# One tile of each chunk fetched by SyncE, row by row, in a two-layer graph network

### What does this kernel compute?

```python
# layer 0: graph attention, 4 heads of 32
xl = (x @ W_lin.T).reshape(N, H, C)
ef = (edge_attr @ W_edge.T).reshape(-1, H, C)
x_j = xl[src]
x_i = xl[dst]
alpha = (x_i * att_src).sum(-1) + (x_j * att_dst).sum(-1) + (ef * att_edge).sum(-1)
alpha = leaky_relu(alpha, 0.2)
e = exp(alpha - segment_max(alpha, dst)[dst])
alpha = e / (segment_sum(e, dst)[dst] + 1e-16)
out = segment_sum(x_j * alpha[..., None], dst).reshape(N, H * C) + bias + x
out = elu(layernorm(out) * ln_gamma + ln_beta)
x = layernorm(x + out)
# layer 1: 8 heads of 16
alpha = sum(q[dst] * w * k[src], axis=-1) / sqrt(16) * cutoff
x = layernorm(x + segment_sum(alpha[..., None] * v[src], dst).reshape(N, 128))
```

### Which lines change?

For the chunks 1 to 16 GpSimd leaves out tile 75. SyncE fetches its 128 rows, each with a DMA of its own from `x_table` to its partition of the ring: six behind the loads of each of the 12 groups, and the other 56 behind the load for `finish`. The row numbers come to SBUF once, and SyncE loads up to 24 of them into registers at a time. VectorE waits for both parts of the rows ahead of L981. SyncE's loop over the groups of a chunk is unrolled. The counts that GpSimd waits for follow.

```diff
+FETCHED = LAST_TILES - 1
+FETCH_A_GROUP = 6
...
-        def chunk(s):
+        row_regs = [sp.alloc_register(f"sp_row0{u}") for u in range(4 * FETCH_A_GROUP)]
+
+        def load_indices(s, first_row, rows):
+            sp.reg_load(row_regs[:rows], k["fetched_idx"][0:1, bass.DynSlice(s * P - P + first_row, rows)])
+
+        def fetch(s, t, u):
+            row = sp.snap(row_regs[u], min_val=0, max_val=NODES - 1)
+            sp.dma_start(x_rows[t:t + 1, bass.DynSlice(s % 2 * CHUNK_TILES + FETCHED, 1), :].rearrange("p o w -> p (o w)"),
+                         k["x_table"][bass.DynSlice(row, 1), :]).then_inc(fetched[0 if t < FIRST_ROWS else 1], 16)
+
+        def group_loads(s, v, group, start, u):
+            sp.wait_ge(dst_used, 2 * v + u + 1)
+            sp.dma_start(dst_all[u], k["dst_row"][0:1, bass.DynSlice((s * CHUNK_GROUPS + group) * GP, GP)]
+                         .to_broadcast([P, GP])).then_inc(dst_in[u], 16)
+            sp.wait_ge(scores_added, 2 * v + u + 1)
+            sp.dma_start(ai_win[:, group * (ROWS + HEADS0):group * (ROWS + HEADS0) + HEADS0],
+                         k["ai_table"][bass.DynSlice(start, WIN), :, :].rearrange("n s h -> (n s) h")).then_inc(ai_in[u], 16)
+
+        def chunk(s, fetching):
 
             sp.wait_ge(runs_used, s + 1)
             sp.dma_start(runs_dst, k["dst_runs"][bass.DynSlice(s, 1), :, :].rearrange("o p n -> (o p) n"))\
               .then_inc(runs_in, 16)
             with sp.Fori(0, passes) as r:
-                with sp.Fori(0, HALF // 2) as i:
+                for i in range(HALF // 2):
+                    if fetching:
+                        load_indices(s, 4 * i * FETCH_A_GROUP, 4 * FETCH_A_GROUP)
                     for e in range(2):
                         v = sp.snap(visit)
-                        first_group = s * CHUNK_GROUPS + 4 * i + 2 * e
+                        group = 4 * i + 2 * e
                         sp.wait_ge(ea_used, v + 1)
-                        sp.dma_start(ea_pair[e], k["ea_turned"][bass.DynSlice(first_group, 2), :, :]
+                        sp.dma_start(ea_pair[e], k["ea_turned"][bass.DynSlice(s * CHUNK_GROUPS + group, 2), :, :]
                                      .rearrange("g p e -> p g e")).then_inc(ea_in[e], 16)
-                        starts = window_starts(sp, regs, k["base_sb"], first_group, r)
+                        starts = window_starts(sp, regs, k["base_sb"], s * CHUNK_GROUPS + group, r)
                         for u in range(2):
-                            sp.wait_ge(dst_used, 2 * v + u + 1)
-                            sp.dma_start(dst_all[u], k["dst_row"][0:1, bass.DynSlice((first_group + u) * GP, GP)]
-                                         .to_broadcast([P, GP])).then_inc(dst_in[u], 16)
-                            sp.wait_ge(scores_added, 2 * v + u + 1)
-                            sp.dma_start(ai_win[:, bass.DynSlice((4 * i + 2 * e + u) * (ROWS + HEADS0), HEADS0)],
-                                         k["ai_table"][bass.DynSlice(starts[u], WIN), :, :].rearrange("n s h -> (n s) h"))\
-                              .then_inc(ai_in[u], 16)
+                            group_loads(s, v, group + u, starts[u], u)
+                            if fetching and i == e == u == 0:
+                                wait_here(sp, dve_to_pe, STEPS * s - STEPS + 1, sp_gate)
+                            if fetching:
+                                for n in range(FETCH_A_GROUP):
+                                    fetch(s, (group + u) * FETCH_A_GROUP + n, (2 * e + u) * FETCH_A_GROUP + n)
                         sp.reg_add(visit, visit, 1)
+
+        def fetch_rest(s):
+            for first in range(FIRST_ROWS, P, len(row_regs)):
+                rows = min(len(row_regs), P - first)
+                load_indices(s, first, rows)
+                for u in range(rows):
+                    fetch(s, first + u, u)
 
         sp.wait_ge(zeros_set, 1)
         sp.wait_ge(k["ai_out"], 16)
-        chunk(0)
+        chunk(0, False)
+        sp.wait_ge(k["fetched_idx_in"], 16)
         with sp.Fori(1, CHUNKS) as s:
             next_indices(s)
-            chunk(s)
+            chunk(s, True)
             finish(s - 1)
+            fetch_rest(s)
         finish(CHUNKS - 1, FIN_LAST)
 
...
-        ALL = 16 * CHUNK_TILES
-        RAW = 16 * RAW_TILES
+        FIRST = 16 * (CHUNK_TILES - RAW_TILES)
+        ALL = 16 * (CHUNK_TILES - 1)
 
...
             for t in range(RAW_TILES if first else 0, tiles):
+                if t == FETCHED and not first:
+                    continue
                 if t >= 8 and t % 4 == 0 and not first:
                     follow(t, s)
                 pool.indirect_dma_start(x_rows[:, h * CHUNK_TILES + t, :], None, k["x_table"],
...
         with pool.Fori(0, PAIRS) as i:
-            chunk(1, 2 * i + 1, CHUNK_TILES, ALL * (i + 1) - RAW)
+            chunk(1, 2 * i + 1, CHUNK_TILES, FIRST + ALL * i)
             chunk(0, 2 * i + 2, CHUNK_TILES, ALL * (i + 1))
-        chunk(1, CHUNKS - 2, CHUNK_TILES, ALL * (PAIRS + 1) - RAW)
+        chunk(1, CHUNKS - 2, CHUNK_TILES, FIRST + ALL * PAIRS)
         chunk(0, CHUNKS - 1, LAST_TILES, ALL * (PAIRS + 1))
-        pool.wait_ge(gathered[0], ALL * (PAIRS + 1) + 16 * LAST_TILES - RAW)
+        pool.wait_ge(gathered[0], FIRST + ALL * PAIRS + 16 * (LAST_TILES - 1))
...
+        fetch_due = [counter(dve, f"dve_fetch_due0{i}") for i in range(2)]
+        CREDIT = 16
+        for due in fetch_due:
+            dve.reg_add(due, due, CREDIT)
...
         def maxima(s):
 
+            for i in range(2):
+                wait_here(dve, fetched[i], dve.snap(fetch_due[i]), dve_gate)
             dve.wait_ge(chunk_ready, s + 1)
             dve.tensor_tensor(out=score.rearrange("p h t -> p t h"), in0=score.rearrange("p h t -> p t h"),
                               in1=x_rows[:, bass.DynSlice((s % 2) * CHUNK_TILES, CHUNK_TILES), MROW:XROW],
@@ -1148,12 +1191,14 @@
...
+                dve.reg_add(fetch_due[0], fetch_due[0], 16 * FIRST_ROWS)
                 pair(0, True)
                 with dve.Fori(1, CHUNK_GROUPS // 2) as g:
                     pair(g, False)
                 dve.drain()
                 add(1, dve.snap(before, min_val=0, max_val=NODES), 2 * dve.snap(c_visit) - 1)
                 next_pass()
+            dve.reg_add(fetch_due[1], fetch_due[1], 16 * (P - FIRST_ROWS))
             dve.drain().then_inc(rows_released, 1)
```

More of the change, by code:

```diff
@@ L97, in wait_here, with program @@
     eng.sem_inc(gate, 1)
-def program(nc, xT, xpad, src_idx0, src_tile, dst_tile, dst_row, dst_runs, base_rep, last_rep, base_row,
+def program(nc, xT, xpad, src_idx0, fetched_src, src_tile, dst_tile, dst_row, dst_runs, base_rep, last_rep, base_row,
             ea_turned, ea, ew, w_linT, w_lin, att, w_edge, att_edge, wqkvT, rows, fin_row, ident, iota, node_of, own_tile, sel, sel_heads, fold,
@@ L131, in program @@
     idx1 = den_cols[:, 0:GROUPS1 * GROUP].bitcast(I32)
+    fetched_idx = den_cols[32:33, 0:(CHUNKS - 1) * P].bitcast(I32)
     we_att = sb("we_att", [P, GROUP * HEADS0])
@@ L191, in program @@
     first_idx_in = S("first_idx_in")
+    fetched_idx_in = S("fetched_idx_in")
     raw_in = S("raw_in")
@@ L213, in prepare_sync @@
         sp.dma_start(idx0[1], src_idx0[1, :, :]).then_inc(idx0_in, 16)
+        sp.dma_start(fetched_idx, fetched_src).then_inc(fetched_idx_in, 16)
         sp.wait_ge(ones_set, 1)
@@ L333, in program @@
         x_table=x_table, ai_table=ai_table, q_table=q_table, kv_table=kv_table, xpad=xpad,
-        ai_out=ai_out, src_idx0=src_idx0, src_tile=src_tile, dst_row=dst_row, dst_runs=dst_runs, ea_turned=ea_turned,
+        ai_out=ai_out, src_idx0=src_idx0, fetched_idx=fetched_idx, fetched_idx_in=fetched_idx_in, src_tile=src_tile, dst_row=dst_row, dst_runs=dst_runs, ea_turned=ea_turned,
         ea=ea, ew=ew, x1_table=x1_table, fin_sb=fin_sb, rows_sb=rows_sb, w_sb=w_sb, out=out, ident_sb=ident_sb, iota_sb=iota_sb,
@@ L468, in layer0 @@
     gathered = [S(f"gathered{i}") for i in range(2)]
+    fetched = [S(f"fetched{i}") for i in range(2)]
+    FIRST_ROWS = CHUNK_GROUPS * FETCH_A_GROUP
     chunk_ready = S("chunk_ready")
@@ L931, in on_vector @@
         for credit, n in ((rows_released, 2), (ea_used, 2), (dst_used, 2), (scores_added, 2), (runs_used, 1),
-                          (summed, 2), (x_fin_used, 1), (fin_written, 1), (q_part_copied, 1)):
+                          *((part, CREDIT) for part in fetched), (summed, 2), (x_fin_used, 1), (fin_written, 1), (q_part_copied, 1)):
             dve.sem_inc(credit, n)
@@ L1716 @@
         "src_tile": src_p[:slots1].reshape(GROUPS1 * GROUP, P).T,
+        "fetched_src": src_p.reshape(TILES0, P)[FETCHED::CHUNK_TILES][1:].reshape(1, -1),
         "dst_tile": dst_p.reshape(TILES0, P).T,
```

### What does the profiler show before the change?

One profiled execution on the slowest core, in us unless ns is written; L12 is line 12 of the kernel. 1 busy time (PEld: TensorE's weight loads), 2 busy tenths in 40 slices (PEclk: granted clock), 3 DMA queues, 4 the chain that ended last, 5 costly groups with the idle time before them and its releaser, 6 DMA issues.

```text
span 5017.9 us, 43409 instructions
## 1 busy us (share of the span) xinstructions
PE 2060.7 (41%) x10559; PEld 1712.1 (34%) x10559; DVE 2555.8 (51%) x4266; ACT 252.0 (5%) x644; POOL 3050.9 (61%) x3231
## 2 busy tenths in 40 slices
PE   2344444434444444454433333333333433433434
PEld 1233333323333332333323333333333333333333
DVE  1244444444444444445455556555556556555555
ACT  0000000000000000000010000000000000000000
POOL 6266666666666666666626666666666666666664
PEclk6566666666666666666665555555555555555555
DMA  5233443333344333434425555555555555555554
GB/s 136 76 102 104 114 115 104 101 92 110 105 114 115 106 99 97 117 93 116 116 82 186 188 178 188 190 177 185 189 177 189 190 177 189 189 176 186 189 178 133
DMA packets 359060, 710.61 MB, mean 142 GB/s; under 512 B 128675, under 2 KB 215972, under 8 KB 345828
## 3 DMA queue, kind: packets, MB, share of 16 engines
q0 software_dynamic: 128960, 323.63, 23.5%
q1 hardware_dynamic: 184200, 355.51, 21.0%
q10 hardware_dynamic: 45852, 30.97, 2.0%
HBM read 682.05 MB, written 27.79 MB: 141 GB/s over the span
## 4 chain that ended last, share of the span: by engine, by line
another core or an unknown queue 37%; issue 21%; DVE 15%; DVEq 15%; PE 7%; ACT 2%; DMA 1%; SPq 1%; ACTq 0%; POOL 0%; POOLq 0%
DVEq L1616 4%; DVE psum L1607 4%; DVEq L1620 4%; DVE work L1521 4%; PE psum L710 3%; DVEq L1628 1%; DVEq L1579 1%; PE psum L717 1%; ACT work L831 1%; PE psum L725 1%; DVE psum L1617 1%; DVEq L1230 1%; DMA x_table<-work 0%; DVEq L1228 0%
## 5 line engine op out<-in xcount | busy, mean ns | idle before, releaser
L595 POOL DMA_INDIRECT ring<-x_table,idx_all x1584 | 1497.7, 946 | 987.8 <-issue 444.4
L1369 POOL DMA_INDIRECT ring<-kv_table,den_cols x1516 | 1432.9, 945 | 796.8 <-issue 433.3
L1404 PE MATMUL psum<-work,ring 128*128 128x42 f32 x3200 | 705.6, 419 | 427.1 <-issue 410.6
L1404 PEld LDWEIGHTS psum<-work,ring 128*128 128x128 f32 x3200 | 690.8, 332 | 455.5 <-issue 437.8
L710 PE MATMUL psum<-work 128*42 128x132 f32 x3232 | 600.8, 362 | 82.1 <-issue 72.2
L1397 PE MATMUL psum<-ring,work 126*128 126x128 bf16 x1616 | 190.6, 312 | 1055.2 <-DVE ring L1613 1035.9
L710 PEld LDWEIGHTS psum<-work 128*42 128x42 f32 x3232 | 491.4, 160 | 158.5 <-issue 86.0
L1397 PEld LDWEIGHTS psum<-ring,work 126*128 126x128 bf16 x1616 | 164.0, 145 | 1070.6 <-DVE ring L1613 1051.0
L1531 DVE TENSOR_TENSOR sumT<-sumT,psum 128x42 f32 x202 | 39.1, 193 | 841.2 <-remote 837.9
L954 DVE TENSOR_TENSOR work<-dst_pair,psum 126x1024 bf16<-126x1024 int32 x204 | 249.2, 1221 | 214.0 <-issue 120.5
L1066 DVE TENSOR_TENSOR sumT<-sumT,psum 128x42 f32 x202 | 40.2, 199 | 486.4 <-PE psum L718 421.6
(11 more groups left out here) (214 smaller groups left out, 2013.4 us busy)
## 6 DMA issues: line engine op xcount, KB each, us to landing
dst_pair<-dst_row_dram SPq DMA_DIRECT2D x204, 512.0 KB
dst_pair<-dst_row_dram SPq DMA_DIRECT2D x101, 1024.0 KB
ring<-ea_dram SPq DMA_DIRECT2D x101, 1024.0 KB
ring<-x_table,idx_all POOLq DMA_INDIRECT x1584
ring<-kv_table,den_cols POOLq DMA_INDIRECT x1516
ea_pair<-ea_turned_dram SPq DMA_DIRECT2D x102, 128.0 KB
kv_table<-work ACTq DMA_DIRECT2D x16, 512.0 KB
ring<-q_table SPq DMA_DIRECT2D x202, 31.5 KB
```

Of the source, the lines that this page charges most:

```text
L595: pool.indirect_dma_start(x_rows[:, h * CHUNK_TILES + t, :], None, k["x_table"], bass.IndirectOffsetOnAxis(idx[h][:, t:t + 1], 0))\
L1369: pool.indirect_dma_start(kv[p % BUFS][:, t, :], None, k["kv_table"][0:NODES + WIN, :], bass.IndirectOffsetOnAxis(index[:, tile:tile + 1], ...
L1404: last = pe.matmul(sum_ps[u], message[e][:, u * GROUP + t, :], onehot[e][:, u * GROUP + t, :], start=t == 0, stop=t == GROUP - 1)
```

### How fast was the old version?

| what | us |
|---|---|
| median of 3 runs (lowest, highest) | 5018.55 (5017.26, 5020.11) |
| the profiled execution, its own time | 5019.79 |
| its span | 5017.9 |
| GpSimd, L595, 1584 gathers: busy, idle before them | 1497.7, 987.8 |
| VectorE, whole span, busy | 2555.8 (51%) |
| TensorE, whole span, busy | 2060.7 (41%) |
| L981, 17 times: first and last start | 225.2, 2544.0 |
| L981: idle before it, by "issue" and by GpSimd's queue | 75.0 and 11.5 |

### Did it help?

The kernel now needs 23.2% more time.

The changed kernel takes 6179.47 us (median of 8 runs, 6161.45 to 6201.0) against 5017.1 us (8 runs), a ratio of 1.2315 (95% interval 1.2295 to 1.2336): 1162 us slower. The profiled execution spans 6174.3 us. What follows the last first step of the maxima (the messages of the last chunk and the second layer) is as long as before: 2473.7 us against 2473.9. The sixteen full chunks ahead of it took 2318.8 us before (225.2 to 2544.0) and take 3487.2 us now, 73 us more a chunk. The line of the first step of the maxima is L1024 now, the one-hot column made from SyncE's loads is L995 (L954 before), and a row's DMA is L549.

The account below looks back on a forecast made before the run. The prediction took a chain through VectorE, TensorE, ScalarE and GpSimd to bound the first layer. It summed 5018.5 less 16 (shorter gather run) plus 4 (VectorE's added steps) to about 5007 us, range 4985 to 5055.

Parts of the forecast that it names:

- What bounds the kernel: First layer: no engine busy throughout; a slot's period is a chain through VectorE, TensorE, ScalarE and GpSimd.
- One gather less: GpSimd's run of tiles 72 to 91 ends 1.25 us sooner; VectorE gains some 1.05 us in 15 slots, about 16 us.
- the late steps: VectorE's small steps late in GpSimd's run of tiles 72 to 91: each waits about 1.24 us, on the chain to L842.
- the price of a row: SyncE's cost per fetched row: estimated 0.5 us with register work, from one small load's 0.39 us issue.
- six rows hide behind a group: SyncE: six rows take 3 us of a group of over 6 us, hidden except perhaps at a slot's first groups.
- 56 rows fit in 51.7 us: SyncE before the next slot: last rows take 28 us and fit unless slow stretches exceed 0.9 us a row.
- The way to the other side: SyncE's rows delay next groups' loads in slow stretches, 3 us a slot, 48 us; near 5050 us; slower chance 0.31.
- The 4 us for VectorE's added waits and register steps: VectorE's two added waits and register steps stand on the chain, costing about 0.25 us a slot.

### Why was the prediction wrong?

The main cause of the 1162 us is the time that SyncE, whose queue works in order, needs to issue 128 more small DMAs a chunk. In one middle chunk the 72 rows behind the groups took 74.5 us of its queue and the 56 last rows 83.2 us, and the engine had room for about half of that: a chunk became 73 us longer. With the 72 rows behind the groups alone the kernel took 606 us more than with the tile fetched by nobody, and with the 56 last rows alone 616 us more; together that is somewhat more than the whole loss.

- **What bounds the kernel.** The prediction described a chain through VectorE, TensorE, ScalarE and GpSimd, with SyncE aside. That held for the kernel before, where SyncE's queue was 1% of the chain that ended last. It is 41% of it now, and in the changed kernel's trace SyncE does not wait once between 560 and 3600 us. The engine that had been free became the bound in both halves of a chunk.

- **One gather less.** The prediction said that GpSimd's own 1.25 us falls into its idle time, and that some 1.05 us in each of 15 chunks, 16 us, comes back because a slow stretch of VectorE ends sooner. With the tile fetched by nobody, against the unrolled loop alone, the kernel was 15.0 us faster (4948.12 against 4963.15 us). The size was right, and 14.1 us of it lie in VectorE's finish, from its first step to the step behind ScalarE's copy, as forecast. One reading was too simple: in the trace of before the late steps do not each wait 1.24 us, but in turn 1.18, 0.54, 0.56, 1.24, 0.54, 0.57, 1.25, 1.23 and 1.24 us.

- **The failed step, part one: the price of a row.** The prediction estimated 0.5 us a row, from a neighbouring load's issue of 0.39 us. A row's DMA holds the queue for 0.69 us (median of 2048) and comes with register steps, so six rows take 5.4 us from the first start to the last end where nothing disturbs them, and 56 rows take 55.2 us in the last chunk, 0.99 us each. The neighbouring load has another shape, and its 0.39 us is no price for a row: with rows of 64 floats instead of 136 the issue took 0.55 us, and the ratio to the kernel before fell from 1.23 to 1.14.

- **Part two: six rows hide behind a group.** They were put at 3 us of a group that takes over 6 us. A pair of groups took 11.3 to 12.7 us in the steady part of a chunk. With twelve rows at 0.9 us, some 11 us, beside SyncE's own loads and register steps, it takes 16.6 to 19.4 us, and the first two pairs of a middle chunk, where GpSimd gathers without a pause at first, take 30.0 and 24.0 us. The destinations, which have a lead of two groups only, then come late: VectorE waits 893 us for them in the sixteen chunks. With two rows behind each group and no last rows most of the cost is hidden, but not all: 0.19 us a row is left.

- **Part three: 56 rows fit in 51.7 us.** The prediction set the bound itself, 0.9 us a row, and named slow stretches as what could break it. Even the undisturbed row is over it (55.2 us for the 56), and while GpSimd gathers without a pause a row takes 2.1 to 2.9 us on average, so that the 56 rows take 83.2 us in a middle chunk. VectorE waited 44.67 us for them in that chunk and 654 us in all. The same slow stretch was read from VectorE's steps for the gain, and was not put on SyncE's steps for the cost, though the trace of before shows SyncE's own loads in one. While GpSimd gathers, 10.5 us lie between the first load of edge features in a chunk and the load of destinations behind it; one pair later, with the run of gathers over, the same two loads are 1.6 us apart:

```profile
1111.35 0.70 SPq L546 DMA_DIRECT2D ea_pair<-ea_turned_dram  x1
1121.84 0.02 SPq L551 DMA_DIRECT2D dst_pair<-dst_row_dram  x1
...
1131.01 0.38 SPq L546 DMA_DIRECT2D ea_pair<-ea_turned_dram  x1
1132.62 0.33 SPq L551 DMA_DIRECT2D dst_pair<-dst_row_dram  x1
```

- **The way to the other side.** The prediction also gave a slower outcome, rows that hold up the groups' loads in SyncE's slow stretches. That is half of the right mechanism, at 3 us a chunk instead of the 37.9 us measured. It left out the quiet stretches, where a pair of groups became longer too, and the last rows. The price of a row stands behind all of it. Its sum, 5007 plus 48, is 5055 us and not 5050.

- **What was not in the sum.** The unrolled loop of SyncE makes the kernel 14.9 us faster by itself (ratio 0.9972), against nothing in the prediction. The 4 us for VectorE's added waits and register steps were not measured apart.

Of the rival explanations, the unrolled loop fell, since by itself it makes the kernel faster. The DMA engines are less busy in the sixteen chunks than before (a share of 0.26 against 0.38), and rows with half the bytes and twice the packets made the kernel faster (5705.61 us), so the number of packets does not set the time; the bytes were not tried apart from the issue time. The longer program is ruled out for the last rows alone, whose kernel loads hardly more instructions than before (38 packets against 35), and not for the rows behind the groups (113). Whether it is the long run of gathers on GpSimd that stretches the steps of SyncE and VectorE, and by what, stays open: the two come together in time, and no experiment changed the gathers by themselves.

### What carries over to other kernels?

An engine that only issues DMAs is busy with each of them. Multiply the number of added DMAs by the time from one start to the next of the same shape, in a stretch as disturbed as the one it will run in, and compare it with the free time of that queue before the work is moved there; here 128 issues at about 1 us or more replaced one gather worth 0.94 us. Where a queue carries both urgent loads and filler, the filler's whole length comes out of the urgent load's lead, and a lead of two groups is soon used up.

### What did the runs show of the hardware that was not expected?

- A DMA of one row of 544 bytes from a table to one partition took SyncE 0.69 us to issue (median), twice the 0.34 to 0.39 us of loads of 512 KB or of 126 short pieces beside it in a quiet stretch. With 256 bytes a row it took 0.55 us, in spite of 32 packets instead of 16.
- While GpSimd issued indirect gathers every 1.25 us without a pause, a row on SyncE took 2.1 to 2.9 us from start to start on average, against 1.0 to 1.2 us beside an idle GpSimd. VectorE's steps waited in and just behind the same stretch, up to 4.7 us, for nothing that the profile shows.
- Unrolling a loop on SyncE, which turns its counter and some addresses into constants, cut a pair of groups from 32.2 to 19.6 us in a stretch in which GpSimd gathered every 1.25 us.
